# One attention and feed-forward layer on eight cores: the transposing DMAs of the quantized tiles and of the probabilities issued from another queue

## Chip, cores and metric

The kernel runs on all 8 cores of one Trainium2 chip, with no exchange between the cores: each core computes 1024 of the 8192 tokens from its own inputs. The metric is the device time in microseconds of the slowest core.

## What is computed

The input x has 2 sequences of 4096 tokens with 2048 features. The reference is, cut to what matters:

```python
xn = layernorm(x)                                # per token, eps 1e-5
q, k, v = xn @ Wq, xn @ Wk, xn @ Wv              # 16 heads of 128
scores = q k^T / sqrt(128), kept where 0 <= pos_q - pos_k < 2048
s = softmax(scores) v @ Wo
xh = (xn - mean(xn)) / sqrt(var(xn) + 1e-8)
t = 127 / max|xh| per token
xq = clip(round(t * xh), -128, 127) / t
h = silu(xq @ sign(W_g).T) * (xq @ sign(W_u).T)  # 8192 hidden features
out = x + s * silu(h @ sign(W_d).T)
```

## The kernel before

Each core reads 3072 tokens (its own 1024 and the 2048 before them) as 24 tiles of 128 tokens. Every engine runs one instruction stream in the order written out by hand; lists of steps (`beside_normalization`, `beside_projections`, `beside_gate`) are walked by all engines, each taking the steps that are its own, and semaphores tie them together. TensorE (PE) runs almost without a pause through the stages below.

1. **Normalization, with the first projections beside it** (about 0 to 284 us). ACT loads a tile of x into one of three buffers (`load_x`, L919), DVE takes its statistics (L645 to L657), ACT takes roots (`roots`, L933) and normalizes (`normalize`, L926), PE transposes the tile by matmuls (L419) and ACT copies it out of PSUM (`evict_xn`, L958). Between the tiles PE multiplies units of four projection blocks, which ACT evicts (`evict`, L950 and L952) and the Sync queue (SP) writes to HBM (`spill`, L1139). The last 8 tiles (i = 16 to 23) are also quantized: DVE subtracts the mean (`rounding`, L677), takes the maximum (L680) and scales (L690), ACT converts to f16 (`quantized`, L939), and a transposing DMA (`transpose_xq`, L964, 2048 columns) writes the transposed tile to XQT, from which SP stores it to HBM (`store_xq`, L1130). In the loop of ACT over i, for i from 18, `transpose_xq(i - 2)` is the first call; `load_x(i + 3)` is the last call up to i = 20 and waits for the mean-free tile i. `rounding(i)` waits until `quantized(i - 1)` is done, because both use one buffer.
2. **Attention beside the remaining projections** (284 to about 1120 us). For each of 96 of the 128 pairs of head and tile, j, PE makes 2176 scores (L412), DVE adds the mask and takes the row maximum (L730, L733), ACT takes the exponential (`exponentials`, L1021) into one of two buffers of probabilities, DVE normalizes it (L721). Of its 17 blocks of 128 columns, PE transposes 9 (L419; ACT evicts 8, L1030, and DVE one, L743), and the first 8 are transposed by one DMA (`transposed_by_dma`, L1038, 1024 columns, called D(j) below). The exponential of j + 2 writes the buffer that D(j) reads and waits for D(j) to have landed (semaphore s_dt); the products with the values for a pair of tiles (L456) wait for both D's. There are 28 matmuls of projections between two j: D(j) stands 1 matmul before the scores of j + 1. DVE evicts a projection unit after every 16 matmuls (L711, L713), and after every 64 SP spills a block of 512 KB (L1139). SP also stores the context of two value steps (`store_context`, L1166, 128 KB), 4 matmuls ahead of an odd D. The gpsimd queue (POOL) loads keys, queries and values of the next head (L1274, L1275, L1284), and the weights. Between units 208 and 216 SP loads the eight quantized tiles, 512 KB each (L1182), and then a broadcast of the scales (L1187).
3. **The last 32 pairs beside gate and up products** (about 1120 to 1440 us): the same attention steps, ACT also takes signs of weights (L1046) and silu (L1075). SP has only the context stores here.
4. **Output projection, the remaining gate and up products as pairs, and the down projection** (to 2560 us): no transposing DMA is left in them.

DMAs issued by ACT and by SP go through two hardware queues (q10 and q1 in the profile), those of POOL through q0.

## Time and profile before

| | us |
|---|---|
| runs of the kernel before: median of 3 (lowest to highest) | 2558.09 (2555.37 to 2786.76) |
| profiled execution, its own time | 2561.61 |
| span of its slowest core (core 3), first to last instruction | 2560.1 |
| spans of all cores | 2537.8 to 2560.1 |
| PE busy | 2479.4 (97% of the span) |
| DVE, ACT, POOL busy | 1258.2, 1088.4, 387.6 |

The profile is one execution, shown for its slowest core. A row of a timeline gives start, duration, engine, line, operation and tiles, and in brackets the idle time of the engine just before and what ended it. ACTq and SPq are the sequencers' own work: the time in which a DMA is being issued and nothing else can be on that engine's stream. "issue" as a releaser means that the engine waited for its own sequencer.

### The profile page before, as it was taken

What the parts mean: (1) busy time and instruction counts of PE and PEld (TensorE: products, weight loads), DVE (VectorE), ACT (ScalarE), POOL (GpSimd) and SP (SyncE); (2) the same over time, 40 slices, a digit from 0 to 9 for tenths busy, and PEclk for the clock granted to TensorE, in tenths of its full rate; (3) what the DMA queues carried; (4) which work ended last, traced back from release to release, by engine and by line L of the source; (5) the groups of instructions that cost most, each with busy time, mean ns of one, the idle gap of its engine ahead of it and who ended that gap; (6) DMA issues with size and microseconds to landing.
All of it is one profiled execution on the core that took longest, in us unless ns stands there. A gap on an engine that the chain in (4) does not pass through costs nothing.

```text
span 2560.1 us, 37228 instructions; the slowest of 8 cores (2537.8 to 2560.1 us)
## 1 busy us (share of the span) xinstructions
PE 2479.4 (97%) x13216; PEld 1222.4 (48%) x13216; DVE 1258.2 (49%) x2081; ACT 1088.4 (43%) x1016; POOL 387.6 (15%) x484
## 2 busy tenths in 40 slices
PE   6988899999999999899999999999999999999999
PEld 3543455555555555455555444444444444444444
DVE  3464366566666666566666233676676760101011
ACT  4654233333333333467777202445444552322241
POOL 0000000000000000000000001455455450000000
PEclk9999999999999999999999999999999999999999
DMA  9746756646565656955474677556566559877581
GB/s 223 212 137 146 172 112 132 99 99 118 122 114 79 134 106 128 185 118 103 93 126 85 138 151 146 85 93 111 108 106 116 108 104 227 181 136 147 101 175 48
DMA packets 270932, 328.09 MB, mean 128 GB/s; under 512 B 163232, under 2 KB 204704, under 8 KB 267552
## 3 DMA queue, kind: packets, MB, share of 16 engines
q0 software_dynamic: 42752, 163.60, 36.4%
q10 hardware_dynamic: 155264, 62.93, 13.7%
q1 hardware_dynamic: 72736, 99.18, 13.1%
q8 instruction: 111, 1.82, 0.3%
q14 instruction: 69, 0.57, 0.1%
HBM read 358.68 MB, written 63.44 MB: 165 GB/s over the span
## 4 chain that ended last, share of the span: by engine, by line
PE 83%; DMA 6%; DVE 3%; ACT 3%; issue 3%; ACTq 1%; DVEq 0%; SPq 0%; POOL 0%; POOLq 0%
PE sc L540 13%; PE pa L389 12%; PE sc L605 11%; PE pa L385 8%; PE pa L540 5%; PE pa L605 4%; PE pav L456 4%; PE sc L412 4%; DMA AR<-AR 3%; PE pa L477 3%; PE sc L516 3%; PE pav L540 3%; PE pa L494 3%; PE sc L385 2%; PE pav L419 2%
## 5 line engine op out<-in xcount | busy, mean ns | idle before, releaser
L1046 ACT ACTIVATE AR<-AR 128x2048 f16<-128x2048 bf16 (+1 forms) x192 | 360.0, 1907 | 291.1 <-DMA AR<-wd 201.4
L389 PE MATMUL pa<-AR 128*128 128x512 bf16 x1536 | 358.1, 380 | 0.0
L540 PE MATMUL sc<-AR 128*128 128x512 f16 x1552 | 341.3, 379 | 0.0
L730 DVE CUSTOM_DVE_ANT_0 sc<-sc,MASK 128x1920 f32<-128x1920 f32 x128 | 276.9, 2163 | 112.5 <-PE sc L412 109.3
L1030 ACT COPY AR<-pav 128x1024 bf16<-128x1024 bf16 x95 | 96.2, 1012 | 492.5 <-PE pav L419 492.5
L605 PE MATMUL sc<-AR 128*128 128x512 bf16 x1280 | 286.5, 379 | 0.0
L1021 ACT ACTIVATE AR<-sc,smx 128x2176 bf16<-128x2176 f32 x128 | 266.0, 2078 | 27.0 <-DMA AR<-AR 20.8
L385 PE MATMUL pa<-AR 128*128 128x512 bf16 x1152 | 270.0, 381 | 0.0
L540 PEld LDWEIGHTS sc<-AR 128*128 128x128 f16 x1552 | 151.9, 98 | 183.1
L911 DVE TENSOR_TENSOR AR<-AR,SIL 128x512 f32<-128x512 f32 x32 | 21.9, 686 | 396.8 <-ACT SIL L1122 396.8
L389 PEld LDWEIGHTS pa<-AR 128*128 128x128 bf16 x1536 | 142.7, 98 | 150.3 <-issue 1.6
L605 PEld LDWEIGHTS sc<-AR 128*128 128x128 bf16 x1280 | 125.3, 98 | 151.0
L385 PEld LDWEIGHTS pa<-AR 128*128 128x128 bf16 x1152 | 107.3, 98 | 113.2 <-issue 2.4
L412 PE MATMUL sc<-AR 128*128 128x512 bf16 (+1 forms) x640 | 139.4, 349 | 16.8 <-ACT AR L1021 9.3
L477 PE MATMUL pa<-AR 128*128 128x512 f16 x640 | 152.6, 379 | 0.0
L494 PE MATMUL pa<-AR 128*128 128x512 f16 x640 | 148.1, 379 | 0.0
L540 PE MATMUL pa<-AR 128*128 128x512 f16 x608 | 137.4, 379 | 0.0
L456 PE MATMUL pav<-AR 128*128 128x256 bf16 x1024 | 123.9, 275 | 7.2 <-DMA AR<-AR 7.2
L419 PE MATMUL pav<-IDN,AR 128*128 128x128 bf16 x1344 | 122.8, 222 | 4.0 <-DVE AR L743 3.9
L605 PE MATMUL pa<-AR 128*128 128x512 bf16 x512 | 120.8, 379 | 0.0
L419 PEld LDWEIGHTS pav<-IDN,AR 128*128 128x128 bf16 x1344 | 93.8, 99 | 54.7 <-issue 11.0
L719 DVE RECIPROCAL smx<-smx 128x1 f32<-128x1 f32 x128 | 20.9, 164 | 196.4 <-ACT AR L1021 196.4
(118 smaller groups left out, 2934.6 us busy)
## 6 DMA issues: line engine op xcount, KB each, us to landing
AR<-wg POOLq DMA_DIRECT2D x64, 512.0 KB, 5.3
AR<-wu POOLq DMA_DIRECT2D x64, 512.0 KB, 6.0
AR<-wd POOLq DMA_DIRECT2D x64, 512.0 KB, 6.9
AR<-x_tm ACTq DMA_DIRECT2D x16, 1024.0 KB, 6.9
d_v<-AR SPq DMA_DIRECT2D x24, 512.0 KB, 4.9
d_k<-AR SPq DMA_DIRECT2D x24, 512.0 KB, 7.4
AR<-d_k POOLq DMA_DIRECT2D x16, 768.0 KB, 8.6
AR<-d_v POOLq DMA_DIRECT2D x16, 768.0 KB, 6.4
```

The source lines that it names most:

```text
L385: mm = e.matmul(bank, AR[:, x0:x0 + 128], AR[:, w0:w0 + 512], start=(k == 0), stop=(k == DC - 1))
L389: mm = e.matmul(bank, AR[:, w0:w0 + 128], tokens(0, b if kind == "k" else 4 + b, k), start=(k == 0), stop=(k == DC - 1))
L412: mm = e.matmul(SC[:, b * 512:b * 512 + n], AR[:, q0:q0 + 128], AR[:, c0:c0 + n], start=True, stop=True)
L419: tr = e.transpose(bank[:, r * 128:(r + 1) * 128], AR[:, c0 + r * 128:c0 + (r + 1) * 128], IDN[:])
L456: e.matmul(PAV[:, 0:256], AR[:, v0:v0 + 128], pt[:, r:r + 17:16, :], start=(r == 1), stop=False)
L477: mm = e.matmul(BANK[6], f16(w0, 128), tokens(0, qb, k).bitcast(F16), start=(k == 0), stop=(k == DC - 1))
L494: mm = e.matmul(BANK[7], f16(w0, 128), tokens(0, qb, k).bitcast(F16), start=(k == 0), stop=(k == DC - 1))
L540: mm = e.matmul(BANK[m % 8], f16(w0 + k * 128, 128), a[:, k], start=(k == 0), stop=(k == 7))
L605: mm = e.matmul(BANK[qt], AR[:, q0:q0 + 128], AR[:, w0 + i * 512:w0 + (i + 1) * 512], start=(c == 0 and i == 0), stop=(c == 15 and i == 3))
L730: chain(e.tensor_tensor_reduce(SC[:, 128:2048], SC[:, 128:2048], MASK[:, 128 * t + 128:128 * t + 2048], -SCALE, 3e38, ALU.add, ALU.min, sm ...
L1021: e.activation(AR[:, p0:p0 + KEYS], SC[:, 0:KEYS], AF.Exp, bias=smx[:, c0 + 1:c0 + 2], scale=-1.0, accum_out=smx[:, c0 + 2:c0 + 3]).then_i ...
L1046: e.sign(out, AR[:, w0:w0 + 2048]).then_inc(s_sign, 1)
```

## The change

The calls that issue the transposing DMAs are taken out of ACT's stream and put into SP's. In SP's loop over the tiles the store of tile i - 2 now comes first, then the spills, then the transposing DMA of tile i - 1. In the attention stages each D(j) takes its place by the list of steps among the spills, the context stores and the loads of SP. The waits, the buffers and the sizes stay as they are.

```diff
--- before.py
+++ after.py
@@ -957,13 +957,6 @@
                     c0 = xn_col(i) + h * 1024
                     e.copy(AR[:, c0:c0 + 1024], BANK[4 + h].bitcast(BF16)).then_inc(s_tne, 1)
 
-            def transpose_xq(i):
-                e.wait_ge(s_xq, i - OT0 + 1)
-                if i > OT0:
-                    e.wait_ge(s_xqs, 16 * (i - OT0))
-                e.dma_start_transpose(out=XQT.rearrange("p (r n) -> p r n", n=128),
-                                      in_=AR[:, XQB:XQB + 2048]).then_inc(s_xqd, 16)
-
             for i in range(3):
                 load_x(i)
             roots(0)
@@ -972,8 +965,6 @@
             u = 0
             for i in range(CT):
 
-                if i >= OT0 + 2:
-                    transpose_xq(i - 2)
                 if i >= 2:
                     evict_xn(i)
                 if 2 <= i <= 6:
@@ -1001,12 +992,10 @@
                     e.wait_ge(s_xn, i + 1)
                     e.wait_ge(s_xc, i - OT0 + 1)
                     load_x(i + 3)
-            transpose_xq(CT - 2)
             while u < 48:
                 evict(u)
                 u += 1
             quantized(CT - 1)
-            transpose_xq(CT - 1)
             while u < UNIT0:
                 evict(u)
                 u += 1
@@ -1029,15 +1018,6 @@
                 e.wait_ge(s_t, NPART * j + part + 1)
                 e.copy(AR[:, c0 + r0 * 128:c0 + r1 * 128], PT[:, 0:(r1 - r0) * 128]).then_inc(s_pt, 1)
 
-            def transposed_by_dma(j):
-
-                e.wait_ge(s_nrm, j + 1)
-                if j >= 4:
-                    e.wait_ge(s_av, j // 2 - 1)
-                p0, c0 = p_col(j % 2), pt_col(j % 4)
-                e.dma_start_transpose(out=AR[:, c0:c0 + DT * 128].rearrange("p (r n) -> p r n", n=128),
-                                      in_=AR[:, p0:p0 + DT * 128]).then_inc(s_dt[j % 4], 16)
-
             def sign(n):
 
                 w0 = ws_col(n % 8)
@@ -1057,8 +1037,6 @@
             for step in beside_projections():
                 if step[0] == "s" and step[1] == 0:
                     exponentials(0)
-                elif step[0] == "d":
-                    transposed_by_dma(step[1])
                 elif step[0] == "t" and step[2] == 0:
                     evict_part(*step[1:])
                     exponentials(step[1] + 1)
@@ -1067,8 +1045,6 @@
             for step in beside_gate():
                 if step[0] == "g" and step[3] == DC:
                     n = step[1]
-                    if n <= 32:
-                        transposed_by_dma(95 + n)
                     if n < 32:
                         exponentials(96 + n)
                     e.wait_ge(s_gs, n + 1)
@@ -1125,6 +1101,13 @@
 
         @block.sync
         def _(e):
+            def transpose_xq(i):
+                e.wait_ge(s_xq, i - OT0 + 1)
+                if i > OT0:
+                    e.wait_ge(s_xqs, 16 * (i - OT0))
+                e.dma_start_transpose(out=XQT.rearrange("p (r n) -> p r n", n=128),
+                                      in_=AR[:, XQB:XQB + 2048]).then_inc(s_xqd, 16)
+
             def store_xq(i):
                 e.wait_ge(s_xqd, 16 * (i - OT0 + 1))
                 e.dma_start(out=d_xq[i - OT0], in_=XQT).then_inc(s_xqs, 16)
@@ -1143,12 +1126,15 @@
             e.dma_start(out=IDN[:], in_=ident_in).then_inc(s_id, 16)
             b = 0
             for i in range(CT):
+                if i >= OT0 + 2:
+                    store_xq(i - 2)
                 while b < UNIT0 // 4 and ORDER0.index(4 * b + 3) < evicted_after(i):
                     spill(b)
                     b += 1
-                if i >= OT0 + 2:
-                    store_xq(i - 2)
+                if i > OT0:
+                    transpose_xq(i - 1)
             store_xq(CT - 2)
+            transpose_xq(CT - 1)
             store_xq(CT - 1)
 
             e.wait_ge(s_xn, CT)
@@ -1157,6 +1143,15 @@
             while b < UNIT0 // 4:
                 spill(b)
                 b += 1
+
+            def transposed_by_dma(j):
+
+                e.wait_ge(s_nrm, j + 1)
+                if j >= 4:
+                    e.wait_ge(s_av, j // 2 - 1)
+                p0, c0 = p_col(j % 2), pt_col(j % 4)
+                e.dma_start_transpose(out=AR[:, c0:c0 + DT * 128].rearrange("p (r n) -> p r n", n=128),
+                                      in_=AR[:, p0:p0 + DT * 128]).then_inc(s_dt[j % 4], 16)
 
             def store_context(p):
 
@@ -1186,10 +1181,15 @@
                         e.wait_ge(s_cst, 16)
                         e.dma_start(out=f32(CBC, 1024),
                                     in_=d_c.rearrange("t p -> (t p)").partition_broadcast(128)).then_inc(s_cb, 16)
+                elif step[0] == "d":
+                    transposed_by_dma(step[1])
                 elif step[0] == "av" and step[1] % 2 == 1:
                     store_context(step[1])
             for step in beside_gate():
-                if step[0] == "av" and step[1] % 2 == 1:
+                if step[0] == "g" and step[3] == DC and step[1] <= 32:
+                    n = step[1]
+                    transposed_by_dma(95 + n)
+                elif step[0] == "av" and step[1] % 2 == 1:
                     store_context(step[1])
                 elif step[0] == "out":
                     for s in range(2):
```

## Rows read from the trace of the kernel before

**Rows 1.** The page: engines; groups by line (count, busy us, mean ns, idle before).

```profile
PE 2479.4 (97%) x13216; PEld 1222.4 (48%) x13216; DVE 1258.2 (49%) x2081; ACT 1088.4 (43%) x1016; POOL 387.6 (15%) x484
...
L1030 ACT COPY AR<-pav 128x1024 bf16<-128x1024 bf16 x95 | 96.2, 1012 | 492.5 <-PE pav L419 492.5
...
L456 PE MATMUL pav<-AR 128*128 128x256 bf16 x1024 | 123.9, 275 | 7.2 <-DMA AR<-AR 7.2
```

**Rows 2.** The view of waits, PE: us in total, times, longest us.

```profile
PE sc L419 <- ACT AR L926: 27.7, 4, 18.0
PE sc L385 <- ACT AR L958: 10.3, 2, 6.2
PE sc L412 <- ACT AR L1021: 9.3, 5, 2.9
...
PE pav L456 <- DMA AR<-AR: 7.2, 1, 7.2
```

**Rows 3.** The view of cores: span and mean granted clock.

```profile
core 2: 2553.5 us, clock 0.993
core 3: 2560.1 us, clock 0.993
```

**Rows 4.** The timeline, one round of a quantized tile.

```profile
173.86 0.35 ACTq L919 DMA_DIRECT2D AR<-x_tm  x1
...
179.98 2.47 DVE L645 BATCH_NORM_STATS2 bn<-AR 128x6 f32<-128x512 f32 x4 [1.52 <-DMA AR<-x_tm]
...
183.45 0.21 DVE L657 TENSOR_SCALAR cols<-cols,bn 128x1 f32<-128x1 f32 x1
...
184.50 0.23 ACT L933 ACTIVATE cols<-cols 128x2 f32<-128x2 f32 x1
...
189.05 5.63 ACTq L964 DMA_TRANSPOSE SIL<-AR  x1
...
194.78 1.01 ACT L958 COPY AR<-sc 128x1024 bf16<-128x1024 bf16 x1 [8.25 <-issue]
```

**Rows 5.** The timeline, last round with a load, and the end of the stage.

```profile
212.36 0.21 DVE L657 TENSOR_SCALAR cols<-cols,bn 128x1 f32<-128x1 f32 x1
...
213.49 0.23 ACT L933 ACTIVATE cols<-cols 128x2 f32<-128x2 f32 x1
...
233.08 1.24 PE L389 MATMUL sc<-AR 128*128 128x512 bf16 x5 [1.03 <-ACT AR L958]
...
249.67 11.68 ACTq L964 DMA_TRANSPOSE SIL<-AR  x1
...
284.43 1.97 PE L412 MATMUL sc<-AR 128*128 128x512 bf16 x5 [7.37 <-DMA AR<-d_q]
```

**Rows 6.** The instructions of line L1038: ns min/median/max; time to landing.

```profile
L1038 ACTq DMA_TRANSPOSE AR<-AR x128: 1232/1234/4435, 295.2 to 1414.3; - x128
...
DMA to landing us min/median/max: 3.0/4.4/24.2
```

**Rows 7.** The timeline where loads of the next head start.

```profile
477.00 1.23 ACTq L1038 DMA_TRANSPOSE AR<-AR  x1
...
477.54 0.36 SPq L1139 DMA_DIRECT2D d_v<-AR  x1
...
493.08 2.07 ACT L1021 ACTIVATE AR<-sc,smx 128x2176 bf16<-128x2176 f32 x1 [2.64 <-DMA AR<-AR]
```

**Rows 8.** Line L1139, spills from 284 to 1130 us: time to landing.

```profile
DMA to landing us min/median/max: 2.9/6.9/17.5
```

**Rows 9.** The chain of waits from 1030 to 1090 us: start, us, what.

```profile
1048.24 24.24 DMA AR<-AR
...
1072.72 3.57 PE pav L456 x16
```

**Rows 10.** The timeline there: issues of SP beside the D.

```profile
1049.52 2.24 SPq L1182 DMA_DIRECT2D AR<-d_xq  x2
...
1065.08 0.32 SPq L1187 DMA_DIRECT2D AR<-d_c  x1
```

## Prediction

> **What bounds the kernel now.** The page comes first: PE is busy 2479.4 of 2560.1 us, so all its pauses together are 80.7 us [rows 1, 3]. A change that only moves DMA issues from one queue to another can win no more than a part of the rest. ACT is not the bound on average: ahead of its 95 copies at L1030 it stood idle 492.5 us, waiting for PE [rows 1]. Then the view of waits of PE says which pauses ACT or the moved DMAs end: 27.7 and 10.3 us for the normalized tile and for its copy out of PSUM (stage 1; 18.0 of the 27.7 are one wait, for the first tile), 9.3 us for an exponential and 7.2 us for a transposing DMA (attention) [rows 2]. Last, the timeline and the chain of waits show what stands behind each of these. The spans differ between cores, 2560.1 on core 3 and 2553.5 on core 2, for example [rows 3], so what one core alone gains counts only down to the next.
>
> **Stage 1, what the transfer off ACT removes.** Eight transposing DMAs go from ACT to SP. One held ACT for 5.63 us, and the copy behind it started after 8.25 us of idle time [rows 4]; there are four of this kind, each just behind a load of x, and the last one held it 11.68 us [rows 5]. It would be wrong to count 4 x 5.6 = 22 us. What closes a round in this stretch is another loop: load x(i+3) issued at 173.86; landed, and statistics begun at 179.98; last small step of the statistics at 183.45 + 0.21 = 183.66; then the root at 184.50, and right behind it the quantization that frees the buffer for the next subtraction, which lets the next load go [rows 4]. The load is not touched by the change. ACT was ready for the root only 184.50 - 183.66 = 0.84 us after its input. With the 5.6 us gone from ACT, the load and the statistics are late next, and the round gets shorter by 0.84 us, not 5.6. In the fourth and last such round it is 213.49 - 212.57 = 0.92 us [rows 5]. Four rounds at 0.84 to 0.92: 3.5 us. Behind them PE runs through to the 1.03 us that it waits for a copy at 233.08, where ACT had been held by the wait for a store; that wait is SP's now and the 1.03 us go [rows 5]. Sum 4.5 us at the end of the tiles.
>
> Does it reach the scores? The first scores start at 284.43, after 7.37 us of waiting for the queries that SP spilled late and POOL loaded [rows 5]. SP comes to that spill only behind the transposing DMA of tile 23, issued at 249.67, with four weight loads just ahead of it. The change keeps that order: SP instead of ACT is held for the 11.68 us. ACT gets free, but PE would only wait longer at 284. All of this hangs on unit 47 being done by PE, so it moves ahead by the 4.5 us as a whole. I take -4.5. Bounds: 0, if the moved transposing DMAs, which now start right after the quantization behind 184.50 and so ahead of the next load, cost the load what the rounds gain; and -10, if the tail (the 11.68 us and the waits for stores) shrinks too.
>
> **Attention, ACT's time.** The 128 issues cost ACT 1.234 us each, 158 us in all [rows 6]. They are worth nothing: ACT's next instruction waits for PE's transposes anyway, which is the 492.5 us of idle time over 95 copies, 5.2 us each [rows 1]. The cover is far thicker than the price. 0 us; if the cover failed everywhere it would be a gain, but no row suggests it.
>
> **Attention, what SP's order adds.** D(j) now stands in one stream with 42 spills, 32 context stores, 8 tile loads and the load of scales. Two costs. First the wait in SP: where a spill stands 3 or 7 matmuls ahead of a D, its block is evicted by DVE only after the normalization that D waits for. In [rows 7] D went out at 477.00 and the spill at 477.54 + 0.36, so D would leave 0.9 us later; behind a context store about as much, up to 2 us. Second the queue: D stands behind what SP has issued. A D alone lands in 3.0 us, a spill alone in 2.9 [rows 6, 8], so in quiet stretches D lands at about 0.9 + 2.9 + 3.0 = 6.8 us. The exponential that needs it comes 13 to 16 us after the issue (493.08 - 477.00 = 16.1 with a stall of 2.64 in it, so 13.4 without) [rows 7]. The cover holds in quiet stretches, price 0. Conversely, the spills wait for D's normalization in SP's stream; their buffer is needed again two blocks, 128 matmuls, later, so that is free as well.
>
> Where loads pile up the cover is used up already. At 477 a weight load, the keys and queries of a head, a spill and D are together: D lands after 16 us and the exponential starts late by 2.64 us. There are four such places on core 3, one per group of 16 pairs, and the fifth of the five waits in the 9.3 us is the pile of tile loads below [rows 2, 7]. In such a pile D is already the one that lands last, after all bytes of the others. Putting it behind the spill changes the order within the same work, so it lands about as before, plus at most the 0.9 us and the tail of the spill. I take +0.5 us each, +2. Bounds: four times 2.9 us, the time of a spill alone, +12; and -7, the four stalls gone.
>
> The Trainium skill, "DMA: Bandwidth & Descriptors", section "Queues, rings and completion order", speaks against the change here: an engine takes packets in turn from the queues that have work, but within one queue keeps the order, so D loses its own turn and gets the place behind the spill. Rows agree as to the turns: the D was issued before the spill and both were long in flight together. By the rule alone a D with a spill ahead would never be sooner than now.
>
> **The pile of tile loads, 1024 to 1084 us.** The chain of waits shows one D in flight for 24.24 us, from 1048.24, and the value products behind it start at 1072.72 and take 3.57 us [rows 9], where 1024 such matmuls in 123.9 us make 1.9 us for 16 [rows 1]. SP issued two tile loads at 1049.52 and after, that is after this D, and the loads of scales at 1065.08 [rows 10]. Today these later loads share the engines with D. In SP's own stream they stand behind D. By the list of steps the order is D88, spill, tile loads 3 and 4, context, D89 (the one of 24.24 us), tile loads 5 and 6, D90, spill, tile load 7, scales, D91. So D88 and D89 get free of what follows them: their stalls (1.9 of the 9.3 us, and the 7.2 us) should go, and 3.57 - 1.9 = 1.7 us of slow matmuls with them, together 10.8 us. What is late next is D91, the first D behind the loads of scales: the whole pile must pass before it, and the pile took until about 1084 (1065.08 + the 19 us that such loads took). With PE 9 us earlier, D91 is due at about 1080. I take 3.8 us of a new stall there. Net -7. Bounds: -10.8, nothing new; and +10, if D90 and D91 each stall by half of what the old 24.24 us exceeded the 13.4 us of cover.
>
> **Sum.** On core 3: -4.5 + 0 + 2 - 7 = -9.5, from 2560.1 to 2550.6. Core 2 has no wait of the 7.2 us kind, for it -4.5 + 2 gives 2553.5 - 2.5 = 2551.0. The slowest core ends near 2551, 9 us sooner. The profiled execution is 2561.6 and so 3.5 above the median of 2558.1; the same 9 us off the median give 2549 us. The stretches without transposing DMAs, from 1440 us on, are untouched.
>
> **Rivals.**
> A. Only the sequencer time matters: the pile lands as before and D's place means nothing. Then stage 1 alone stays: 2558.1 - 4.5 = 2554 us. For it: in a pile all bytes must pass in any order. Against: D89's 24.24 us contain loads issued after it. In this sense the Trainium skill, "DMA: Bandwidth & Descriptors", section "Issuing engines are not separate DMA queues": all issuing engines use the same 16 DMA engines, and another issuer saves only issue time. No row contradicts it so far.
> B. Slower: a D waits in SP's queue. The place is each of the four head boundaries, the D behind the slow store of the scales at unit 160, and D90, D91 in the pile of tile loads. Price: 12 + 3 + 10 = 25 us, less the 4.5 of stage 1 and the 10.8 of D88 and D89: +10, 2568 us. It decides from the point where D's landing passes 13.4 us after the normalization. For it: four D's are over that limit already, and everything ahead in SP's queue adds. Against: 6.8 us in quiet stretches.
> C. Stage 1 loses: the transposing DMAs, now ahead of the loads of x, delay them by more than 0.9 us per round; up to the 3.0 us that a D takes alone, 4 x 3 = 12 us instead of the gain of 3.5. With the rest as forecast (-1.0, +2, -7): 2558.1 + 6 = 2564 us. For it: nothing of the kind shares the engines with a load of x now. Against: the load is only asked for 2 us later.
> That the change does nothing at all would give 2558 and is counted with A.
>
> **Chances.** Forecast (2544 to 2552) 0.45; A 0.25; B 0.15; C 0.15. Range: 2536, all lower bounds but a few us, to 2566, so that it takes in A, C and half of B. A measurement of this kernel can tell about 2% from no change, 51 us. Of PE's pauses of 80.7 us a gain of 51 would have to take two thirds, and the four waits read above are only 54.5; a loss of 51 would need 128 D's stalling 0.4 us each, against a cover of 6 us in quiet stretches. So faster by over 2%: 0.01, within 2%: 0.96, slower by over 2%: 0.03.
>
> **What would show it.** Right: ACT's copies L958 without the 8 us of "issue"; rounds of a tile about 0.9 us shorter with the root right behind the statistics; first scores at about 280; the wait of L456 for a transposing DMA gone and the D's between 1040 and 1065 landing in under 12 us; a small stall at D91. Wrong: loads of x taking over 7 us; waits of PE for L1021 rising above 15 us in total; D's with a spill ahead landing later than 13 us outside the piles; new waits of PE in the stretch from 1120 to 1440.

## The result and the profile after

The changed kernel takes 2556.94 us (median of 20 runs), the kernel before 2566.18 us run beside it (20 runs; the 2558.09 us above is the median of three). The ratio is 0.9971, with a 95% interval from 0.9958 to 0.9985: about 7.5 us faster, clearly resolved, and far less than the 2% that the prediction had called the limit of a measurement. The ratios and the means of runs in this document leave out runs in which a whole die ran at a lower granted clock, which the two medians here hold, and some of the runs left in have pairs of cores at about 0.985 instead of 0.995, which widens the intervals of the kernels a, m and n below.

The page of the changed kernel (core 6, the slowest), groups by line with count, busy us, mean ns and idle time before. The copies are L1019 now, the exponentials L1010:

```profile
PE 2469.3 (97%) x13057; PEld 1222.7 (48%) x13216; DVE 1259.3 (49%) x2081; ACT 1089.2 (43%) x1016; POOL 387.2 (15%) x484
...
L1019 ACT COPY AR<-pav 128x1024 bf16<-128x1024 bf16 x95 | 96.1, 1012 | 493.9 <-PE pav L419 493.9
...
L1010 ACT ACTIVATE AR<-sc,smx 128x2176 bf16<-128x2176 f32 x128 | 265.9, 2078 | 14.9 <-DMA AR<-AR 8.7
...
L412 PE MATMUL sc<-AR 128*128 128x512 bf16 (+1 forms) x582 | 129.5, 346 | 19.7 <-DMA AR<-d_q 12.0
```

Its view of waits of PE, us in total, times, longest:

```profile
PE sc L419 <- ACT AR L926: 32.8, 5, 18.3
PE sc L412 <- DMA AR<-d_q: 12.0, 1, 12.0
PE sc L385 <- ACT AR L958: 8.5, 3, 4.8
PE sc L412 <- ACT AR L1010: 4.6, 2, 4.1
...
PE pav L456 <- DMA AR<-AR: 2.4, 1, 2.4
```

Beside [rows 1, 2]: ACT's idle time ahead of its copies is as it was, 493.9 against 492.5 us. PE waits for an exponential 4.6 us where it was 9.3, and for a transposing DMA 2.4 us where it was 7.2. But it waits more for the normalized tile (32.8 against 27.7) and for the first queries (12.0 against 7.37 in [rows 5]). The cores, beside [rows 3]:

```profile
core 3: 2539.3 us, clock 0.995
...
core 6: 2555.0 us, clock 0.992
```

Core 3 is 20.8 us shorter than in the profile before, and another core is slowest: 2555.0 against 2560.1. Most of the 20.8 us is not the change's. In 79 more executions of the kernel before, core 3 took 2537.7 to 2560.0 us, 2548.2 in the mean, the means of the eight cores lie between 2545.9 and 2549.2, and each of them was the slowest in some execution. The profile before shows core 3 at its worst. The time is that of whichever core meets the longest stalls in an execution, so the mean over the cores says more than any one core. It went from 2549.8 to 2544.9 us between the two profiles. To see where, I read from each core's trace the start of the first scores and of every eighth exponential, and took the mean over the cores (us; each column but the first is a stretch of eight of the 128 steps):

```
                first    steps  steps  steps  steps   steps    steps
                scores   0-8    16-24  32-40  64-72   88-96    0 to 127
before          284.5    66.0   69.5   68.6   69.0    70.8     1109.3
after           285.0    67.1   67.5   67.8   68.0    67.7     1103.9
```

Stage 1 gained nothing: over the traces of all kernels below that leave the rounds of a tile as they are, the mean of the first scores is 282.7 to 284.5 us with the tiles' transposing DMAs on ACT, and 282.6 to 285.0 with them on SP. Attention gained at the boundary in steps 16 to 24 and at the pile of tile loads (steps 88 to 96), and lost at the first boundary. The gains of 0.8 and 1.0 us in steps 32 to 40 and 64 to 72 are no larger than the difference between two traces: a and c below, with the D's issued as before, have 67.4 to 68.0 us there. Where nothing piles up the 1.2 us per issue on ACT were worth nothing, as forecast: steps 72 to 88 take 134.1 us before and 134.0 after. In the pile of tile loads the mechanism forecast shows: on core 3 the transposing DMAs of the probabilities from 1025 to 1075 us land in 4.4 to 8.9 us, against up to 24.24 us in [rows 9].

```profile
L1153 SPq DMA_TRANSPOSE AR<-AR x6: 1216/1226/2804, 1031.4 to 1073.8; - x6
...
DMA to landing us min/median/max: 4.4/5.8/8.9
```

The new stall that I had put at D91 is absent on every core; core 6 has no wait of PE at all from 1020 to 1095 us. Stage 1, in the timeline of core 6, one round to hold against [rows 4]:

```profile
172.51 0.21 DVE L657 TENSOR_SCALAR cols<-cols,bn 128x1 f32<-128x1 f32 x1 [0.29 <-DVE cols L654]
172.82 0.20 ACT L933 ACTIVATE cols<-cols 128x2 f32<-128x2 f32 x1 [2.42 <-DVE cols L657]
...
175.01 1.94 SPq L1108 DMA_TRANSPOSE SIL<-AR  x1
...
176.34 0.33 ACTq L919 DMA_DIRECT2D AR<-x_tm  x1
...
183.01 2.47 DVE L645 BATCH_NORM_STATS2 bn<-AR 128x6 f32<-128x512 f32 x4 [2.07 <-DMA AR<-x_tm]
```

The root is 0.10 us behind its input, where it had been 0.84: the 0.84 us was gained, as forecast. But the transposing DMA of the tile now goes out 1.33 us ahead of the load of x, and load to statistics takes 183.01 - 176.34 = 6.67 us, against 6.12 in [rows 4]. What ACT gave to the round, the load took: the last four loads of x were issued 14.2 us apart in the mean over the cores before, and 14.1 after.

### The profile page after: what moved, and what is told of

Its sections match the earlier page's. It is cut to its first block, busy times and chain, and to the rows that moved or that the text cites. A ratio compares the mean times of both kernels' runs of the same rounds, so it can differ in the third digit from the quotient of the medians.

```text
span 2555.0 us, 37069 instructions; the slowest of 8 cores (2538.6 to 2555.0 us)
## 1 busy us (share of the span) xinstructions
PE 2469.3 (97%) x13057; PEld 1222.7 (48%) x13216; DVE 1259.3 (49%) x2081; ACT 1089.2 (43%) x1016; POOL 387.2 (15%) x484
## 4 chain that ended last, share of the span: by engine, by line
PE 83%; DMA 6%; DVE 4%; issue 3%; ACT 3%; DVEq 0%; SPq 0%; POOL 0%; ACTq 0%; POOLq 0%
PE sc L540 13%; PE pa L389 12%; PE sc L605 11%; PE pa L385 9%; PE pa L540 5%; PE pa L605 4%; PE pav L456 4%; PE sc L412 4%; PE sc L516 3%; PE pa L477 3%; PE pav L540 3%; PE pav L419 2%; PE pa L494 2%; PE pav L605 2%; DVE sc L730 2%
## 5 line engine op out<-in xcount | busy, mean ns | idle before, releaser
L1019 ACT COPY AR<-pav 128x1024 bf16<-128x1024 bf16 x95 | 96.1, 1012 | 493.9 <-PE pav L419 493.9
L605 PE MATMUL sc<-AR 128*128 128x512 bf16 x1254 | 284.7, 379 | 1.4
L1010 ACT ACTIVATE AR<-sc,smx 128x2176 bf16<-128x2176 f32 x128 | 265.9, 2078 | 14.9 <-DMA AR<-AR 8.7
L412 PE MATMUL sc<-AR 128*128 128x512 bf16 (+1 forms) x582 | 129.5, 346 | 19.7 <-DMA AR<-d_q 12.0
L456 PE MATMUL pav<-AR 128*128 128x256 bf16 x1024 | 123.3, 274 | 2.4 <-DMA AR<-AR 2.4
L419 PEld LDWEIGHTS pav<-IDN,AR 128*128 128x128 bf16 x1344 | 93.9, 99 | 55.0 <-issue 11.3
L389 PE MATMUL sc<-AR 128*128 128x512 bf16 x512 | 117.1, 387 | 0.0
```

The lines of the kernel that those rows point to most:

```text
L389: mm = e.matmul(bank, AR[:, w0:w0 + 128], tokens(0, b if kind == "k" else 4 + b, k), start=(k == 0), stop=(k == DC - 1))
L412: mm = e.matmul(SC[:, b * 512:b * 512 + n], AR[:, q0:q0 + 128], AR[:, c0:c0 + n], start=True, stop=True)
L419: tr = e.transpose(bank[:, r * 128:(r + 1) * 128], AR[:, c0 + r * 128:c0 + (r + 1) * 128], IDN[:])
L456: e.matmul(PAV[:, 0:256], AR[:, v0:v0 + 128], pt[:, r:r + 17:16, :], start=(r == 1), stop=False)
L605: mm = e.matmul(BANK[qt], AR[:, q0:q0 + 128], AR[:, w0 + i * 512:w0 + (i + 1) * 512], start=(c == 0 and i == 0), stop=(c == 15 and i == 3))
L1010: e.activation(AR[:, p0:p0 + KEYS], SC[:, 0:KEYS], AF.Exp, bias=smx[:, c0 + 1:c0 + 2], scale=-1.0, accum_out=smx[:, c0 + 2:c0 + 3]).then_i ...
```

## The experiments

Capital D(j) is the transposing DMA of probabilities j, as in the prediction. The ratios are to the kernel before, run beside each of the others. Times of steps and of first scores are means over the eight cores of one trace, so a difference under 1 us can be chance.

**One half of the change at a time.** a: only the transposing DMAs of the tiles on SP. b: only those of the probabilities.

```
a_tiles:  transpose_xq  from @block.scalar to @block.sync, as in the change
          transposed_by_dma  left in @block.scalar
b_prob:   transpose_xq  left in @block.scalar
          transposed_by_dma  from @block.scalar to @block.sync, as in the change
```

> Only the eight transposing DMAs of the quantized tiles go to SP, the D's stay on ACT. Theory 1 (the change gains only in the pile of tile loads): first scores within 2 us of before on every core, the waits of PE near 1056 to 1081 still there on some cores, time within 0.15% of before. Rival (stage 1 gains, as forecast): first scores 4.5 us sooner, 0.18% faster.

> Only the D's go to SP. Theory 1: no wait of PE over 1 us near the tile loads on any core, time 0.3% below before (7 us), all of the change's gain. Rival (the gain is stage 1's): no difference from before.

a: 1.0002 [0.9973, 1.0031], which by itself doesn't exclude the rival's 0.18%; the first scores at 282.6 us do, as the kernels without the tiles' half have them at 282.7 to 284.5. b: 0.9957 [0.9934, 0.998], and measured again, with the whole change beside it:

> Only the D's on SP, repeated. Theory 1 (the gain lies with the D's): 0.995 to 0.997 of before again, no wait of PE over 3 us near the tile loads. Chance rival: it falls back to 0.998 to 1.0.

> The changed kernel once more, beside the three below on one chip. If the tile part (first experiment) and the probability part (second) simply add, it is at most 0.1% from b_prob_again. If the tiles' DMAs on SP take back a part of the gain, it is 0.1 to 0.2% above b_prob_again: 0.997 against 0.9955 of before.

b 0.9946 [0.993, 0.9963], the whole change 0.9974 [0.996, 0.9989]. All of the gain is with the probabilities, and the tiles' half takes part of it back although alone it shows no cost. Stage 1 is out as a source of gain. In b the first eight steps take 65.3 and 65.8 us; in the whole change 67.1 and 70.2. That was the first hint: the loss sits at the first head's boundary, about 60 us behind the end of stage 1.

**The pile of tile loads alone.** Two kernels without the moved queue: c makes the loads wait, g spreads them; h is b with the loads spread.

```
c:  in the loop of tile loads (u 208 to 215), and ahead of the load of d_c (j = 90):
+                        e.wait_ge(s_dt[j % 4], 16 * (j // 4 + 1))
g and h:
-                    if 208 <= u < 216:
-                        i = u - 208
+                    if 202 <= u < 218 and u % 2 == 0:
+                        i = (u - 202) // 2
```

> Kernel before, with every D on ACT; only each load of a quantized tile and the load of the scales waits in SP until the D that stands before it in the steps has landed. Theory 1 (the late D's come from loads issued after them that share the engines): the waits of PE near the pile go as in the changed kernel, D89 lands in under 15 us, time 0.3% below before. Rival (it is the queue: packets of a D lose their turn only because ACT's queue is another one): the D's there still take over 20 us and the time is that of before.

> Kernel before, all transposing DMAs on ACT; the eight loads of quantized tiles are issued one per two projection units (from unit 202) and no longer one per unit (from 208). Theory 1 (the time lost is the crowd of DMAs at the tile loads, whatever the queue): D88 to D91 land in under 10 us on nearly all cores, the waits of PE there go, 0.3% below before. Rival (D's are late because their queue takes turns with SP's): D's stay at 13 us and more, no gain.

> D's on SP and the tile loads spread as well. Theory 1: both remove the same waits, so within 0.1% of b_prob_again. Rival (two separate gains): 0.2% or more below b_prob_again.

c: 1.0009 [0.9993, 1.0026], a miss. D88 and D89 got free, but the loads that waited piled up later: core 6 stood 10.2 us before the scores at 1065 to 1082 us.

```profile
PE sc L412 <- ACT AR L1021: 10.2, 1, 10.2
```

g: 0.9989 [0.9977, 1.0001]. Steps 88 to 96 take 67.7 us instead of 70.8, just as in the changed kernel, and yet the time hardly moves. h: 0.9948 [0.9932, 0.9965], no more than b. So the pile of tile loads is a real stall and worth about 3 us in the mean, but it isn't the main part of the gain. In h it adds nothing, as b has already removed it.

**The weights ahead of the first scores.** The changed kernel, with the four weight loads that stand beside the last tile's transposing DMA held until it has landed:

```
+            e.wait_ge(s_xqd, 16 * (CT - OT0))
             for c in range(4):
                 load_fourth("k", 1, c)
```

> The changed kernel; POOL's four weight loads wait until the transposing DMA of tile 23 has landed. If that DMA of 16 us sets the first scores, it lands in 4.3 us, SP spills the queries 10 us sooner, and PE's wait of 7 us at the first scores goes (the projections last until about then): 6 to 9 us below the changed kernel, 0.55% below before. If the chain to the scores hangs on something else, or PE then waits for the weights, no gain on the changed kernel.

0.9996 [0.9982, 1.001], a miss. In the timeline of its slowest core the transposing DMA was short (issued 250.77, its store at 255.07, where [rows 5] has 11.68 us for the issue alone), and still PE waited as long for the queries:

```profile
250.77 1.98 SPq L1108 DMA_TRANSPOSE SIL<-AR  x1
255.07 0.32 SPq L1113 DMA_DIRECT2D d_xq<-SIL  x1
255.55 0.33 SPq L1142 DMA_DIRECT2D MASK<-masks  x1
255.60 2.11 POOL L1262 DMA_DIRECT2D AR<-wk  x4 [149.13 <-PE sc L389]
...
288.31 1.97 PE L412 MATMUL sc<-AR 128*128 128x512 bf16 x5 [7.44 <-DMA AR<-d_q]
```

The weights now shared the engines with the mask and the spills of keys and queries. The first scores came at 284.4 us, against 283.6 to 285.0 in the whole change. The 11.68 us that I had kept for a part of the path weren't on it alone. One more thing came out: the first eight steps took 65.4 us in e, against 67.1 to 70.2 in the whole change, and at the first head's boundary POOL's loads had moved by 0.35 us against the D. But steps 88 to 96 took 73.1 us in e, against 67.7, and in this trace that is where e loses against the changed kernel. On six of its cores PE waited for a D in the pile of tile loads, 7.1 us for one on core 2, although the D's are on SP's queue:

```profile
L1153 SPq DMA_TRANSPOSE AR<-AR x6: 1242/3652/12369, 1028.5 to 1076.7; - x6
...
DMA to landing us min/median/max: 10.5/15.2/22.1
```

No other kernel with the D's on SP's queue shows such a wait, in 14 traces of eight cores each. So the moved queue nearly always removes this stall, and not by necessity; what brought it back in e, no run here shows.

**The order of D and the loads of keys and queries.** That is what the timelines show. Core 7 of the changed kernel and core 7 of b, both from the second measurement:

```profile
345.99 0.36 SPq L1122 DMA_DIRECT2D d_k<-AR  x1
...
346.51 1.51 SPq L1153 DMA_TRANSPOSE AR<-AR  x1
346.74 0.53 POOL L1274 DMA_DIRECT2D AR<-d_k  x1 [2.46 <-PE sc L412]
347.26 0.55 POOL L1275 DMA_DIRECT2D AR<-d_q  x1
...
366.99 2.07 ACT L1010 ACTIVATE AR<-sc,smx 128x2176 bf16<-128x2176 f32 x1 [8.11 <-DMA AR<-AR]
...
369.30 1.97 PE L412 MATMUL sc<-AR 128*128 128x512 bf16 x5 [7.58 <-ACT AR L1010]
```

```profile
346.58 0.37 SPq L1126 DMA_DIRECT2D d_k<-AR  x1
346.91 0.53 POOL L1275 DMA_DIRECT2D AR<-d_k  x1 [2.46 <-PE sc L412]
347.12 2.10 SPq L1154 DMA_TRANSPOSE AR<-AR  x1
347.43 0.55 POOL L1276 DMA_DIRECT2D AR<-d_q  x1
...
358.95 2.08 ACT L1021 ACTIVATE AR<-sc,smx 128x2176 bf16<-128x2176 f32 x1
```

The same four transfers within 1.3 us, in both. Where the D is issued 0.23 us ahead of the load of d_k, the load of d_q lands 19.5 us after its issue, and ACT and then PE wait for the D, PE for 7.58 us; where it is 0.21 us behind, the same load lands in 10.6 us and nobody waits. This core shows the largest difference; the means over the cores, 15.8 against 11.3 us, are in the table below. Three kernels force the order. i: the whole change, and the D's 6, 22, 38, 54 and 70 issued only behind POOL's loads. k: the same in the kernel before, with the D's on ACT's queue. j: kernel b, with the loads held back by a memset of 0.52 us, so that the D comes first.

```
i and k, GpSimd, behind the loads of head h:
+                if h in (2, 4, 6, 8, 10):
+                    e.memset(SIL[:, 0:8], 0.0).then_inc(s_mk, 1)
i and k, transposed_by_dma(j):
+                if j in (6, 22, 38, 54, 70):
+                    e.wait_ge(s_mk, (j + 10) // 16)
j, GpSimd, ahead of the loads of head h:
+                if h in (2, 4, 6, 8, 10):
+                    e.memset(SIL[:, 0:512], 0.0).then_inc(s_mk, 1)
+                    e.wait_ge(s_mk, h // 2)
```

> The kernel after, with one wait more: at the five heads whose loads of keys and queries are issued together with a spill, the transposing DMA of the probabilities beside them (6, 22, 38, 54, 70) is issued only once GpSimd has issued both loads. In the kernels after it stands 0.2 us ahead of the load of d_k at the first of them and 0.1 us behind it at the others, in the kernel before 1.0 to 1.3 us ahead. Theory O, the order of issue sets how long the pile lasts (d_q lands 14 to 16 us after its issue where the transposing DMA is ahead, 10 to 12 where it is behind): the first of these loads of d_q falls from 14.2 to 15.8 us to about 11, the first eight units of attention take 65.5 us instead of 67.1 to 70.2, and the time is that of the kernel with only the probabilities moved, ratio 0.9945 to 0.996. Theory Q, what counts is that spill and transposing DMA share a queue and the first pile of after was long by chance: nothing changes, ratio 0.997. Theory E, the wait makes the transposing DMA late and the exponentials that need its buffer wait: 1 to 2 us more at each of five places, ratio 1.0.

> The kernel before, with all transposing DMAs on ACT's queue as they were, but the same five issued only once GpSimd has issued the loads of keys and queries. ACT stands still for 1.5 to 2 us at five places. Theory O: the d_q loads at these heads fall from 13 to 16 us to 10 to 12, units 16 to 24 take 67.5 us instead of 69.5, and half of the gain of the moved queue comes without moving it: ratio 0.997 to 0.9985. Theory Q: the loads stay at 13 to 16 us, and the time stays or grows by up to 5 us for ACT's waits, ratio 1.0 to 1.002.

> The kernel with only the transposing DMAs of the probabilities moved to SP, with the loads of keys and queries of the same five heads held back by a small memset on GpSimd (0.5 to 1 us), so that the transposing DMA stands ahead of them by about 0.5 us, while spill and transposing DMA still share SP's queue. Theory O: the d_q loads take 13 to 16 us again instead of 10 to 12, PE waits 1 to 4 us for them at several heads, the first eight units take 67 to 70 us and units 16 to 24 take 69 us instead of 67.3; 4 to 8 us are lost against the kernel without the memset, ratio 0.997 to 0.998. Theory Q: only the memset itself is lost where the loads are waited for, under 1 us each at the heads, ratio 0.995.

i: 0.9948 [0.9936, 0.996], as theory O had it. k: 0.9993 [0.998, 1.0006], less than it had. j: 1.0066 [1.0053, 1.0079], slower than the kernel before: the direction is that of theory O, but some 30 us are lost against b, where 4 to 8 were expected. In the kernel before the D stands even further ahead, so the order alone doesn't account for j. The loads held back by the memset and the D in one queue with the spill are what else differs, and no run here tells them apart. In j's slowest core, 6:

```profile
346.94 0.52 POOL L1279 MEMSET SIL<- 128x512 f32 x1 [2.10 <-PE sc L413]
346.98 0.37 SPq L1127 DMA_DIRECT2D d_k<-AR  x1
347.52 2.29 SPq L1155 DMA_TRANSPOSE AR<-AR  x1
348.01 0.53 POOL L1281 DMA_DIRECT2D AR<-d_k  x1 [0.55 <-POOL SIL L1279]
348.53 0.55 POOL L1282 DMA_DIRECT2D AR<-d_q  x1
...
369.19 2.08 ACT L1022 ACTIVATE AR<-sc,smx 128x2176 bf16<-128x2176 f32 x1 [9.75 <-DMA AR<-AR]
```

In i the longest wait of PE for an exponential or a transposing DMA between 300 and 1100 us, over all eight cores, is 0.5 us. On its core 7 the loads stand at 343.70 and 344.21, the D behind them at 345.00:

```profile
342.94 0.36 SPq L1123 DMA_DIRECT2D d_k<-AR  x1
...
343.70 0.53 POOL L1277 DMA_DIRECT2D AR<-d_k  x1 [2.46 <-PE sc L413]
344.21 0.55 POOL L1278 DMA_DIRECT2D AR<-d_q  x1
344.75 0.13 POOL L1282 MEMSET SIL<- 128x8 f32 x1
345.00 1.89 SPq L1156 DMA_TRANSPOSE AR<-AR  x1
```

The traces, at the boundaries where a spill, a D and the loads of a head meet (one first boundary and four later ones on each of eight cores; when the D was issued, measured from the issue of the load of d_k, minus is ahead; then the mean time from issue to landing of the load of d_q and of the D, us):

```
               queue   first boundary          later boundaries
               of D    D at    d_q    D        D at    d_q    D
before         ACT    -1.30   11.5   12.9     -0.95   13.3   14.8
a              ACT    -1.30   11.4   11.1     -0.95   12.3   13.4
c              ACT    -1.30   11.6   12.2     -0.95   12.3   13.2
g              ACT    -1.30   11.5   12.4     -0.95   13.2   14.8
j              SP     -0.50   14.4   15.7     -0.54   13.8   14.6
after          SP     -0.24   13.7   14.3     +0.11   11.5   12.5
after, again   SP     -0.23   15.8   17.1     +0.11   11.8   12.6
d              SP     -0.23   13.7   14.6     +0.11   11.3   12.3
b              SP     +0.20   10.6   11.9     +0.11   11.1   12.4
b, again       SP     +0.21   11.3   12.0     +0.11   11.3   12.4
h              SP     +0.20   10.2   11.3     +0.11   10.7   11.9
e              SP     +0.12   11.6   12.3     +0.11   11.8   12.9
k              ACT    +1.31    9.0   10.1     +1.31    8.9    9.4
i              SP     +1.31    9.5    9.8     +1.31    8.9    9.7
```

For the landings the queue makes no difference where the D stands behind both loads: k and i, with the D's on ACT's queue and on SP's, agree to about 0.5 us. With the D ahead no two rows have the same order on both queues, so there the queue is not tested by itself. The order does make a difference. With a D ahead of the loads the load of d_q takes 12.3 to 15.8 us, with a D just behind the first of them 10.2 to 11.8, with a D behind both 8.9 to 9.5. The bytes are the same in every row, so it isn't only a matter of whose turn it is: the whole pile takes longer. The first boundary with the D's on ACT's queue is an exception in all four kernels that have it: 11.4 to 11.6 us at -1.30, lower than its order would say. Why the pile takes longer when a transposing DMA comes first, no run here shows.

With the same landings, k gains far less than i. Over all its runs the mean of its cores is 2.0 us below the kernel before beside it, that of i 8.5 us. The waits of PE show two reasons. The stall of the tile loads is still there on k's slowest core, 7. And ACT, which holds the wait for POOL's loads in k, is late with its next copy out of PSUM: on every core PE waits five times for L1031, once for each of the five D's, 1.7 to 3.6 us in all. These waits are in neither the kernel before nor i:

```profile
PE pav L457 <- DMA AR<-AR: 7.4, 1, 7.4
PE sc L413 <- ACT AR L1022: 2.5, 1, 2.5
...
PE pav L420 <- ACT AR L1031: 2.3, 5, 0.7
```

Steps 16 to 24 show both sides: 67.9 us in k, 67.2 in i, 69.5 before. So ACT's time does count where it stands still for a wait in front of a copy, and SP is the cheaper place for a wait. The kernel that would hold both remedies on ACT's queue, k with the tile loads spread as in g, was not run; how much the queue is worth beyond them stays open.

**The load of x in stage 1.** d: the changed kernel, the tile's transposing DMA issued only once the load of x has landed (tiles 16 to 19).

```
                 if i > OT0:
+                    if OT0 < i < CT - 3:
+                        e.wait_ge(s_x[(i + 3) % 3], 16 * ((i + 3) // 3 + 1))
                     transpose_xq(i - 1)
```

> The kernel after, with the transposing DMA of the quantized tiles 16 to 19 issued only once the load of x of that round has landed. Theory 1 (stage 1 gained nothing because the transposing DMA, now 1.3 us ahead of the load of x on another queue, slows this load from 5.9 to 6.5 us and the next tile waits for it): loads of x fall below 6 us, each of the four rounds is 0.5 us shorter or more, and the first scores come 2 us sooner. Theory 2 (the rounds are set by the memory's rate whatever the order): the transposing DMA lands as late as its store is due, and the first scores come when they came, 285 us in the mean over the cores, ratio 0.997.

0.9977 [0.9963, 0.9991]. The theory of the rounds holds; the time is no better than the changed kernel's 0.9971 and 0.9974. Core 6:

```profile
171.62 0.33 ACTq L919 DMA_DIRECT2D AR<-x_tm  x1
...
176.52 2.47 DVE L645 BATCH_NORM_STATS2 bn<-AR 128x6 f32<-128x512 f32 x4 [0.31 <-DMA AR<-x_tm]
176.59 1.92 SPq L1108 DMA_TRANSPOSE SIL<-AR  x1
...
184.33 0.33 ACTq L919 DMA_DIRECT2D AR<-x_tm  x1
```

Load to statistics is 4.90 us now and the round 184.33 - 171.62 = 12.71 (13.0 in the mean over the cores, where the changed kernel has 14.1). Over the last four loads of x and all cores the mean from issue to landing is 5.98 us in the kernel before (the transposing DMA issued behind the load and in flight with it), 6.65 after (1.3 us ahead of it) and 5.03 in d (behind its landing). The other traces agree: 5.9 to 6.1 us in all nine with the tiles' transposing DMAs as before, 6.5 to 6.7 in all six with them ahead of the load, 5.0 to 5.2 in all five with them behind its landing. The first scores come at 279.3 us instead of 285.0. That this did not show in the time is in part unexplained. Steps 0 to 8 and 8 to 16 took 67.5 and 68.3 us, 1.5 more than after, the D at the first boundary still being 0.2 us ahead of the loads; and the profiled execution was the fastest of d's runs.

**Both together, and each without the other.** m: the changed kernel with the waits of d and of i. o: b with the wait of i, the tiles' DMAs left on ACT. n: m, with the mask's load (1 MB) behind the spills of the first keys and queries instead of ahead of them.

```
n:
-            e.wait_ge(s_xn, CT)
-            e.wait_ge(s_xc, CT - OT0)
-            e.dma_start(out=MASK[:], in_=masks_in).then_inc(s_mask, 16)
             while b < UNIT0 // 4:
                 spill(b)
                 b += 1
+                if b == UNIT0 // 4 - 1:
+                    e.wait_ge(s_xn, CT)
+                    e.wait_ge(s_xc, CT - OT0)
+                    e.dma_start(out=MASK[:], in_=masks_in).then_inc(s_mask, 16)
```

> The kernel after with both waits: the transposing DMAs of tiles 16 to 19 behind the load of x of the round, and those of the probabilities at five heads behind the loads of keys and queries. If the two costs are separate, their gains add: the first scores come 4 to 5 us earlier than after (280 to 281 us in the mean over the cores), the first eight units take 65.5 us instead of 67.5, and the ratio is 0.9948 less 0.0018, so 0.992 to 0.994. If the one only moves the other's collision, the time is that of the better one alone, 0.995.

> Only the transposing DMAs of the probabilities moved, the tiles' left on ACT, and the five behind the loads. If the tiles' half of the change cost its 0.2% only through the order at the first head, which it had shifted by 0.4 us, this kernel is as fast as the same with the tiles moved too: 0.994 to 0.9955. If the tiles' half costs something of its own, this one is faster by 0.2%: 0.992 to 0.9935.

> The kernel m with the load of the mask issued behind the spills of the first keys and queries instead of ahead of them. PE waits 6 to 10 us for the load of d_q that follows these spills, which land 9 us after their issue with the mask's 1 MB beside them. If the mask is what delays them, they land 2 to 3 us sooner and the first scores come 2 to 3 us sooner than in m: ratio 0.991 to 0.993. If the weights of the other queue fill the same time, nothing changes against m, as nothing changed in e.

o: 0.9939 [0.9925, 0.9954], against i's 0.9948: with the order at the heads fixed, the tiles' half costs nothing of its own that these runs can tell. What the tiles' half does to the order at the first head, where it moves the D from 0.20 us behind the load to 0.24 us ahead, was read from the traces; why it does so, no run here shows. m: 0.9968 [0.9936, 1.0] and n: 0.9946 [0.99, 0.9992], too wide to place them, so both ran again with i beside them:

> The kernel after with the five transposing DMAs of the probabilities behind the loads, a second time. As before: ratio 0.9936 to 0.996, no pair of cores at a clock under 0.99.

> The kernel with both waits a second time. If the lower clock of pairs of cores came from the chip and not from this kernel, most executions take 2537 to 2541 us and the ratio is 0.992 to 0.994, below that of i by 0.15 to 0.2%. If it belongs to the kernel (stage 1 with less idle time), a quarter of the pairs shows 0.985 again and the ratio is 0.996 or more, no better than i.

> The kernel with the mask's load behind the spills a second time. The first eight units took 68.0 us instead of 65.2 in it and the exponentials began 2.4 us sooner, so the place of the mask gave nothing in the sum of these two: the same ratio as m within 0.1%, with the same share of executions at the lower clock as m.

i 0.995 [0.9934, 0.9967], m 0.9931 [0.9909, 0.9954], n 0.9932 [0.9911, 0.9953]. m's runs took 2538.53 to 2541.52 us this time, near what its first alternative has. The intervals of m and i overlap, so their times are not told apart. In the traces the two gains add: in m the first scores come at 279.1 and 280.3 us (two traces) against 283.7 and 284.6 in i, and the 128 steps take 1099 us in both. The mean over the cores in these runs is 2547.6 us before, 2538.4 in i and 2535.1 in m.

My expectation for n's second run rested on a misreading. The 68.0 us for its first eight steps came from cores 0 and 1 alone, with 77 us each (their granted clock was 0.986, that of the others 0.995 or more); the other six had 64.8 to 65.3, and in the second trace all eight have 64.8 to 65.6. So the mask's place is worth something: the first exponential comes at 280.2 us in the second trace against 287.1 in m's. In the timeline of its core 2 the mask's load stands behind both spills:

```profile
263.71 0.37 SPq L1123 DMA_DIRECT2D d_k<-AR  x1
264.58 0.45 SPq L1123 DMA_DIRECT2D d_q<-AR  x1
265.20 1.16 SPq L1149 DMA_DIRECT2D MASK<-masks  x1
270.58 0.53 POOL L1280 DMA_DIRECT2D AR<-d_k  x1 [22.51 <-DMA d_q<-AR]
...
277.65 1.97 PE L413 MATMUL sc<-AR 128*128 128x512 bf16 x5 [3.75 <-DMA AR<-d_q]
```

PE waits 3.75 us there instead of 7 to 12. The mean over n's cores is 2531.1 us, 4 us below m's; its slowest core isn't resolved from m's. The best versions are m and n, both 0.7% faster than the kernel before and, by the ratios to it, some 0.4% faster than the changed one.

## Why the prediction was right and wrong

The forecast was 2549 us, 9 us below the 2558.09 it started from. The changed kernel took 2556.94 us: 1.2 us below that number, outside the 2544 to 2552 of the forecast, and nearer to rival A's 2554. The kernel before was slower too when run beside it, and by the ratio of 0.9971 the change is worth 7.5 us. That this is near 9 us is luck: two terms failed in opposite directions, and the third was right in its mechanism but too large. The claim that such a kernel can be told from no change only at 2% was far too coarse, as 20 runs of each resolve 0.15%.

- Stage 1, -4.5: failed. The step "the load is not touched by the change" was wrong. The 0.84 us per round was there and was won, and the load of x took 0.67 us more in the mean (6.65 against 5.98), so the first scores came at 285.0 against 284.5. It is my bound of 0, and the mechanism of rival C at a smaller size: 0.67 us a load, under the 0.9 from which C makes a loss. C's "nothing of the kind shares the engines with a load of x now" was wrong. The transposing DMA was already in flight behind each of these loads, and d shows that without it the load takes 5.03 us. The whole price of sharing is 1.6 us a load, more than the change could have won on ACT. The bound of -10, by the 11.68 us of the last transposing DMA, has no support: e took that time away and the first scores came at 284.4 us. What does hold them back is in part the mask's load: with it behind the spills the first exponential came 2.4 and 6.9 us sooner (n against m, two traces each).
- ACT's time, 0: held for this change (493.9 us of idle time ahead of the copies against 492.5, and 134.0 us for steps 72 to 88 against 134.1). The cover is not thick everywhere: k's waits on ACT cost PE 1.7 to 3.6 us a core.
- The head boundaries, +2: failed, and in sign. I reasoned that a D behind the spill only changes the order within the same work, so that it lands about as before. It doesn't: SP's order put the D from 0.95 us ahead of the load of d_k to 0.11 us behind it, and the load of d_q landed 1.8 us sooner after its issue (11.5 against 13.3), the D 2.2 us. Steps 16 to 24 gained 2.0 us; 32 to 40 and 64 to 72 gained 0.8 and 1.0, which is within the spread of the traces, and 48 to 56 nothing. At the first boundary the same shift, together with that of the tiles' half, ended 0.24 us ahead instead of behind, and 1.1 to 4.2 us were lost.
- The pile of tile loads, -7 on core 3: the mechanism for D88 and D89 was right (4.4 to 8.9 us instead of 24.24) and the stalls of 1.9 and 7.2 us are gone; the 3.8 us of new stall at D91 didn't come. Over all cores it is worth 3.1 us, since only cores 0 and 3 waited for a D there, and e shows that SP's queue does not exclude the stall.
- The sum took core 3's stalls in one execution for the kernel's. Which core is slowest changes from one execution to the next, and in the mean of its executions core 3 is no slower than the others (2548.2 us).

The Trainium skill, "DMA: Bandwidth & Descriptors", section "Queues, rings and completion order", has the engines take turns between queues by packets, and take the descriptors of one queue in their order. By that rule alone a D behind a spill in one queue would never be sooner. The table above disagrees as to the result: with the spill ahead in its own queue the D landed in 11.9 to 12.9 us at the later boundaries, against 13.2 to 14.8 in a queue of its own, though there it also stood ahead of the loads; in the same place, k against i, it was 9.4 against 9.7. Its section "Issuing engines are not separate DMA queues", which stands beside rival A, agrees with the landings of k and i, where the queue alone changed nothing; A as priced (2554 us, stage 1 alone) fell with stage 1. B's stalls at the heads, at D90 and D91 didn't come. Of its places only the D behind the slow store of scales showed, with 2.4 us on core 6, the wait of L456 above.

## What to carry to other kernels

Where a transposing DMA and plain loads that the next step needs are issued within a microsecond or two of each other, the order of issue can matter more than the queue: let a cheap semaphore put the transposing DMA behind the loads, on an engine whose next work can wait (k paid for it on ACT, i didn't on SP), and check that what waits for the transposing DMA has the cover. Before counting what a freed engine gains, look at what the moved transfer will now be in flight with: here the load that closed the loop took back all that the engine gave. And when a change moves a time by little, look at the mean over the cores stage by stage and at halves of the change; a gain of 0.5% and a loss of 0.2% stood behind 0.3%. Don't add up the stalls of one execution's slowest core: in the next execution they are another core's.

## What I had not expected

Moving one issue by 0.4 us, from 0.23 us ahead of a load to 0.21 us behind, changed the landing of the load of d_q in a pile of four transfers from 15.8 to 11.3 us in the mean over the cores, and on one core from 19.5 to 10.6 us, with 7.6 us of PE. A shift of this size came with a change in a stage that had ended about 60 us earlier. And a transposing DMA in flight beside a load of x costs that load 1.0 us when issued just behind it (5.98 against 5.03) and 1.6 us when issued 1.3 us ahead (6.65).
